# One up-projection in float32r, an identity product behind the transposes, the words ahead of com, and com's rows on other partitions by two queues

## The chip, the cores and the metric

The kernel runs on one core of a Trainium2 chip. The metric is device time in microseconds, the median of the runs. TensorE (PE) multiplies, VectorE (DVE), ScalarE (ACT) and GpSimd (POOL) do the rest, SyncE (SP) issues transfers; they talk through semaphores. The profile is of one execution.

## The reference

A residual stream x of 32 sequences, 32 tokens, 128 features goes through four layers. All numbers are float32.

```python
x = x + (zX * lap_x(x) + zY * lap_y(x) + zR * x * (1 - x))          # L0, second differences in both axes
x = x + (einsum('bnh,boh->bno', x, W[subject]) + bias[subject])      # L1, one of 8 matrices per sequence
# L2: feed-forward, with a common rank-16 correction and one of 8 experts' rank-16 corrections
h = relu(x @ wi.T + 2 * (x @ cwi_a.T) @ cwi_b.T + 2 * (x @ Ea[e].T) @ Eb[e].T)
x = x + (h @ wo.T + 2 * (h @ cwo_a.T) @ cwo_b.T + 2 * (h @ Fa[e].T) @ Fb[e].T)
# L3: scores tanh(x @ W1 + b1) @ v, a softmax over one of three masks, pooled rows divided by the mask's count
x = x + pooled
```

## The kernel before

**Layout.** Features lie on the 128 partitions and tokens along the rows. The 1024 tokens are 8 groups of 128. The first two layers work in parts of 2, 2 and 4 groups (`PARTS`), the feed-forward in two chunks of 512 tokens, and what follows it in steps of 4, 2 and 2 groups (`STEPS`).

**The common correction.** `com` holds the rank-16 matrices and the subjects' biases in 16 rows of 1408 numbers. The rest of its 128 partitions is zero, so that matmuls may run over all of them. GpSimd zeroes half of its columns in four pieces, VectorE the other half in one; `com_zeroed` counts to five. Then SyncE's queue brings the rows, between `second` and `wsub` (line 229). ScalarE writes `twice` from it, and TensorE multiplies: the bias product (`hot` picks each sequence's subject), four "wi products" (line 987) that start PS_WI, and four `common_out` products for PS_WO. The input weights are added to PS_WI by an identity product (line 997), 4 blocks of 128 columns, each a float32 matmul that the profile shows as two instructions. ScalarE and VectorE then split PS_WI in `wih` and `wil`.

**Float32r and splits.** Large products run in float32r: each operand is the sum of a high part (a float32r cast) and a low part (operand minus high). Three products, high by high, low by high and high by low, stand for one (`products`). `down` of the first chunk and `up` multiply in float32.

**The first layers of a part.** VectorE and GpSimd make `x1` of neighbour sums and second differences (on TensorE); ScalarE and GpSimd gather each sequence's matrix from `wsub` into `wb`, at a place read from `words`, packed expert numbers that VectorE makes of `prod`; `load_words` reads two at a time into registers. `subject_rows` multiplies, ScalarE copies the rows to `y`, `turn_rows` transposes them, and VectorE adds `x1b` for `x2h` and `x2`. `high_products(0)` multiplies x2h and wih.

**The end of the feed-forward.** `to_mid` and `to_out` multiply the hidden values; VectorE's `pick_mid` keeps the expert's rows of `mid` with a mask; `up(n)` multiplies them by the experts' output matrices into the same bank as `to_out`, and `add_x3` reads that. Behind the first chunk come the second chunk's blocks, its `down` in float32r (`high_down`, `low_down`), and `lora`, which reads `lowh` and `lowl`.

**What sets the order.** Each engine's program is written out by hand, in order, in its own function; nothing is scheduled. Waits are on semaphores alone.

Of the kernel before, what the change touches and what calls it, by code (L numbers as in the profile page):

```python
# [5 lines left out]
F32R = mybir.dt.float32r  # L6
# [7 lines left out]
P = 128  # L14
# [15 lines left out]
def columns(**widths):  # L30
# [28 lines left out]
    "wi_done", "wi_ready", "wih_ready", "wil_ready", "b1h_ready", "b1l_ready", "a2h_ready", "a2l_ready",  # L59
    "a1h_ready", "a1l_ready",  # L60
    "wo_done", "wo_ready", "woh_ready", "wol_ready",
# [7 lines left out]
def program(nc, first, x_t, second, x_next, late, w_subject, common, w_in, b_in, w_out, pool_in, out):  # L69
    with ExitStack() as ctx:  # L70
# [48 lines left out]
        wo, woh, wol = sb("wo", [P, K * D]), sb("woh", [P, K * D], F32R), sb("wol", [P, K * D], F32R)  # L119
        a1h, a1l = sb("a1h", [P, E * R], F32R), sb("a1l", [P, E * R], F32R)  # L120
        a2h, a2l = sb("a2h", [P, K * E * R], F32R), sb("a2l", [P, K * E * R], F32R)

# [101 lines left out]
        @block.sync  # L224
        def _(sp):
            sp.dma_start(x[0], by_batch(x_t)).then_inc(s["d_x0"], 16)
            sp.dma_start(second_sb[:], second).then_inc(s["d_second"], 16)
            sp.wait_ge(s["com_zeroed"], 5)
            sp.dma_start(com[0:P:P // COMMON_ROWS], common).then_inc(s["d_common"], 16)
            sp.dma_start(wsub[:], w_subject).then_inc(s["d_wsub"], 16)  # L230
            sp.dma_start(x1_sb[:], x_next).then_inc(s["d_x1"], 16)
            sp.dma_start(win[:], w_in).then_inc(s["d_win"], 16)
            sp.dma_start(bin_[:], b_in).then_inc(s["d_bin"], 16)
            sp.dma_start(late_sb[:], by_batch(late)).then_inc(s["d_late"], 16)
            sp.dma_start(wout[:], w_out).then_inc(s["d_wout"], 16)
            sp.dma_start(pin[:], pool_in).then_inc(s["d_pool"], 16)

            store(sp, 0, 4)
            store(sp, 4, STEP_2)
            sp.wait_ge(s["d_out"], 16 * 3)  # L240

        @block.gpsimd
        def _(pool):
# [59 lines left out]
            pool.wait_ge(s["a1h_ready"], 1)  # L303
            pool.tensor_tensor(a1l[:], win[:, W_IN["a"]], f32(a1h[:]), ALU.subtract).then_inc(s["a1l_ready"], 1)

            pool.wait_ge(s["type_ready"], 2)
# [19 lines left out]
        def _(act):  # L326
# [62 lines left out]

            act.dma_start(first_sb[:], first).then_inc(s["d_first"], 16)  # L390
            act.wait_ge(s["warm_ready"], 1)
            act.activation(warmed[:], warm[:], ACT.Tanh)
            act.wait_ge(s["d_common"], 16)
            act.activation(twice[:], com[:, COMMON["wi_a"]], ACT.Copy, scale=ALPHA).then_inc(s["twice_ready"], 1)
            word = dict(enumerate(load_words(act, 0, 2)))
            act.wait_ge(s["bias_done"], 1)
# [4 lines left out]
            copy_rows(0)  # L401
            gather(8, 10)
            split_wi(0)
            split_wi(1)
            gather(10, 16)
            copy_rows(1)
# [15 lines left out]
            gather(28, 32)  # L422
            act.copy(a1h[:], win[:, W_IN["a"]]).then_inc(s["a1h_ready"], 1)
            copy_rows(2)
            split_x2(0)
            split_x2(1)
            split_low(2)
            relu(1, 0)
# [18 lines left out]
        def _(dve):  # L447
# [178 lines left out]
            def finish(*gs):  # L626
# [11 lines left out]
            dve.wait_ge(s["d_first"], 16)  # L638
            dve.scalar_tensor_tensor(out=centre[:], in0=zY, scalar=-2.0, in1=zR, op0=ALU.mult, op1=ALU.add)\
                .then_inc(s["centre_ready"], 1)  # L640
            dve.tensor_tensor(prod[:], subjects[0:1], powers[0:1], ALU.mult).then_inc(s["prod_ready"], 1)
            outer_neighbours(0)
            dve.wait_ge(s["prod_ready"], 1)
            with nc.allow_low_precision(reason="multiples of D below 2 ** 24 of it are exact in float32"):
                dve.tensor_reduce(words[:], prod[:].rearrange("p (w k) -> p w k", k=WORD), AX.X, ALU.add)\
                    .then_inc(s["words_ready"], 1)
            scale_neighbours(0)
            scale_second(0)
# [45 lines left out]
            pick_mid(0)  # L694
            split_x2(2)
            pick_low(2)

# [35 lines left out]
        def _(pe):  # L733
# [27 lines left out]
            def common_out(k):  # L761

                wo_a = com[:, COMMON["wo_a"]]
                return pe.matmul(PS_WO[:, D * k:D * (k + 1)], wo_a[:, P * k:P * (k + 1)], com[:, COMMON["wo_b"]],
                                 start=True, stop=True)

            def subject_rows(i, *gs):
# [144 lines left out]
            def to_out(n, k):  # L912
# [7 lines left out]
                          k == 0, False), vl_ready=(s["hl_ready"], K * c + k + 1))  # L920

            def up(n):
                pe.wait_ge(s["mid_ready"], n + 1)
# [56 lines left out]
            keep_warm(0, 1)  # L980
            pe.wait_ge(s["d_common"], 16)
            pe.wait_ge(s["hot_ready"], 1)
# [12 lines left out]
            pe.wait_ge(s["d_win"], 16)  # L995
            for cols in by_group(K):
                last = pe.matmul(PS_WI[:, cols], ident, win[:, W_IN["base"]][:, cols], start=False,  # L997
                                 stop=cols.stop == F)
            last.then_inc(s["wi_done"], 1)
            turn_rows(0)  # L1000
            common_out(2)
            common_out(3).then_inc(s["wo_done"], 1)
# [37 lines left out]
            low_block()  # L1040
            up(0)
            bank_of(1, 1)
            x2_products(2, 1)
            bank_of(1, 2)
            x2_products(2, 2)
# [113 lines left out]
```

## Time and profile before

| | |
|---|---|
| median of 3 runs | 50.59 us (50.38 to 51.14) |
| profiled execution, its own time | 50.79 us |
| its span | 48.9 us |
| TensorE busy | 44.5 us (91%), 393 matmuls |
| VectorE busy | 32.2 us (66%) |
| ScalarE busy | 22.8 us (47%) |
| GpSimd busy | 17.6 us (36%) |
| granted TensorE clock | 0.997 of full speed |

The span is the time between the first and the last instruction that the profile holds; the execution's own time is 1.89 us longer. An average share says little about one stage, so stretches and single rows are read below.

### The profile page before, as it was taken

The page shows a single profiled execution, that of the slowest core. Times are in us where ns is not written, and L with a number is a line of the kernel's source. Part 1 is how long each engine was busy: PE and PEld are TensorE (multiplying, and loading weights), DVE is VectorE, ACT ScalarE, POOL GpSimd, SP SyncE. Part 2 cuts the span into 40 slices and gives each one's busy share as a digit, 9 for nine tenths or more (in the row PEclk, how much of TensorE's full clock was granted, in tenths as well). Part 3 has the DMA queues.
Part 4 walks back from the last instruction along what each step waited for, and adds up shares of the span by engine and source line. Part 5 has one row for each costly group of instructions (what it writes and reads, how often), then busy time and mean ns, then how long its engine had stood idle before and what let it go on. Part 6 is the DMA issues. An engine that isn't in the chain of part 4 may idle for free.

```text
span 48.9 us, 1199 instructions
## 1 busy us (share of the span) xinstructions
PE 44.5 (91%) x393; PEld 38.0 (78%) x393; DVE 32.2 (66%) x88; ACT 22.8 (47%) x74; POOL 17.6 (36%) x36
## 2 busy tenths in 40 slices
PE   3999699999999999999999999999999999989600
PEld 3998696957999988886786798678899989959400
DVE  2339989399669599999739499192954460666610
ACT  0910264883379979950406040475592011555600
POOL 5219349935970901702999600000003300040000
PEclk9999999999999999999999999999999999999998
DMA  0396999940000000000000000000000000000091
GB/s 0 95 221 208 382 345 362 403 180 22 0 0 0 0 0 0 0 0 0 7 7 0 0 13 0 0 0 0 0 0 0 0 0 0 0 0 13 0 362 67
DMA packets 1910, 3.28 MB, mean 67 GB/s; under 512 B 224, under 2 KB 1120, under 8 KB 1904
## 3 DMA queue, kind: packets, MB, share of 16 engines
q1 hardware_dynamic: 1616, 2.99, 18.2%
q10 hardware_dynamic: 288, 0.22, 1.3%
q8 instruction: 3, 0.05, 0.4%
q14 instruction: 3, 0.02, 0.1%
HBM read 2.69 MB, written 0.52 MB: 66 GB/s over the span
## 4 chain that ended last, share of the span: by engine, by line
PE 79%; DMA 7%; DVE 3%; issue 2%; ACT 2%; DVEq 1%; ACTq 0%
PE bank L737 15%; PE bank L738 14%; PE bank L745 11%; DMA com<-common 7%; PE bank L777 5%; PE bank L925 4%; PE bank L972 3%; PE bank L758 3%; PE bank L797 3%; PE bank L839 2%; PE bank L852 2%; PE bank L997 2%; PE bank L987 2%; PE bank L940 2%; PE bank L846 2%; PE bank L910 2%
## 5 line engine op out<-in xcount | busy, mean ns | idle before, releaser
L558 DVE SCALAR_TENSOR_TENSOR hl<-bank,hh 128x512 fp32r<-128x512 f32 x8 | 5.3, 686 | 2.5 <-ACT hh L357 2.5
L357 ACT ACTIVATE hh<-bank 128x512 fp32r<-128x512 f32 x8 | 4.8, 600 | 3.5 <-PE bank L745 3.4
L267 POOL TENSOR_TENSOR part<-e,rden 128x128 f32<-128x128 f32 (+1 forms) x2 | 0.7, 348 | 14.7 <-DVE rden L618 14.7
L332 ACT COPY wb<-wsub 128x128 f32 x26 | 6.0, 300 | 0.0
L750 PE MATMUL bank<-const-float32-0.0 128*128 128x128 f32 x16 | 3.7, 411 | 0.8 <-PEq L1150 0.8
L737 PE MATMUL bank<-hh,woh 128*128 128x256 f32 (+1 forms) x12 | 4.0, 336 | 0.0
L737 PE MATMUL bank<-hh,a2h 128*128 128x256 f32 (+1 forms) x12 | 4.0, 333 | 0.0
L750 PEld LDWEIGHTS bank<-const-float32-0.0 128*128 128x128 f32 x16 | 3.4, 313 | 0.7 <-issue 0.7
L745 PE MATMUL bank<-hl,woh 128*128 128x256 f32 (+1 forms) x12 | 3.8, 320 | 0.0
L738 PE MATMUL bank<-hh,a2l 128*128 128x256 f32 (+1 forms) x12 | 3.8, 319 | 0.0
L738 PE MATMUL bank<-hh,wol 128*128 128x256 f32 (+1 forms) x12 | 3.8, 319 | 0.0
L251 POOL TENSOR_TENSOR rest<-centre,grow 128x256 f32<-128x256 f32 (+1 forms) x3 | 2.6, 854 | 2.4 <-DVE along L461 2.3
L737 PE MATMUL bank<-lowh,b1h 128*128 128x512 f32 x8 | 3.3, 414 | 0.0
L337 ACT COPY y<-bank 128x256 f32<-128x256 f32 (+1 forms) x3 | 1.3, 444 | 4.0 <-PE bank L777 4.0
L745 PE MATMUL bank<-lowl,b1h 128*128 128x512 f32 x8 | 3.1, 391 | 0.0
L738 PE MATMUL bank<-lowh,b1l 128*128 128x512 f32 x8 | 3.1, 390 | 0.0
L353 ACT CAST lowh<-low 128x256 fp32r<-128x256 f32 (+1 forms) x3 | 1.4, 477 | 3.4 <-DVE low L542 3.4
L261 POOL TENSOR_TENSOR x1b<-x,bias 128x256 f32<-128x256 f32 (+1 forms) x2 | 1.7, 834 | 3.3 <-DVE x L498 2.4
L362 ACT ACTIVATE attn<-bank,pin 128x64 f32<-128x64 f32 (+1 forms) x3 | 1.0, 331 | 3.7 <-PE bank L940 3.7
L745 PE MATMUL bank<-hl,a2h 128*128 128x256 f32 (+1 forms) x9 | 2.7, 295 | 0.0
L378 ACT ACTIVATE e<-masked,below 128x32 f32<-128x32 f32 x6 | 1.9, 311 | 1.6 <-DVE below L594 1.6
L777 PE MATMUL bank<-wb,x 128*32 128x128 f32 x64 | 2.5, 278 | 0.1
(134 smaller groups left out, 121.4 us busy)
## 6 DMA issues: line engine op xcount, KB each, us to landing
wout<-w_out SPq DMA_DIRECT2D x1, 576.0 KB, 6.3
wsub<-w_subject SPq DMA_DIRECT2D x1, 512.0 KB, 4.3
win<-w_in SPq DMA_DIRECT2D x1, 320.0 KB, 4.5
bin_<-b_in SPq DMA_DIRECT2D x1, 256.0 KB, 4.9
late_sb<-late SPq DMA_DIRECT2D x1, 256.0 KB, 5.4
out<-res SPq DMA_DIRECT2D x1, 256.0 KB, 2.0
x_sb<-x_next SPq DMA_DIRECT2D x1, 192.0 KB, 4.2
pin<-pool_in SPq DMA_DIRECT2D x1, 146.0 KB, 6.3
```

What stands on the lines that cost most here:

```text
L251: pool.tensor_tensor(rest[:, bs], over_batch(centre[:, bs]), grow[:, bs], ALU.subtract)\
L261: pool.tensor_tensor(x1b[:, bs], x1[:, bs], over_batch(bias[:, bs]), ALU.add).then_inc(s["x1b_ready"], 1)
L332: act.copy(wb[:, b], wsub[:, bass.ds(at, D)]).then_inc(s["wb_ready"], 1)
L357: act.activation(hh[:, c, k], PS_HID[K * c + k][:], ACT.Relu).then_inc(s["hh_ready"], 1)
L378: act.activation(e[:, g], masked[:, g], ACT.Exp, bias=below[:, g:g + 1], accum_out=esum[:, g:g + 1]).then_inc(s["e_ready"], 1)
L558: dve.scalar_tensor_tensor(out=hl[:, c, k], in0=PS_HID[K * c + k][:], scalar=0.0, in1=f32(hh[:, c, k]), op0=ALU.max, op1=ALU.subtract).the ...
L737: pe.matmul(o, wh, vh, start=start, stop=False)
L738: pe.matmul(o, wl, vh, start=False, stop=False)
L745: return [pe.matmul(o, wh, vl, start=False, stop=stop) for o, wh, wl, vh, vl, start, stop in which]
L750: pe.matmul(PS_WARM[where][:, 0:P], zeros, zeros, start=True, stop=True)
L777: last = pe.matmul(PS_ROWS[i][S * q:S * (q + 1), D * g:D * (g + 1)], x1[:, b], wb[:, b], start=True, stop=True)
L925: last = pe.matmul(STEPS[n]["out"][:, gs], wout[:, W_OUT["b"]], mid[:, step_tokens(STEPS[n])][:, gs], start=False, stop=gs.stop == P * STE ...
```

## The change

1. `first_up` takes the place of `up(0)`: three float32r products on 512 columns. For it ScalarE casts `b2h` and `midh`, GpSimd subtracts for `b2l`, VectorE for `midl`. It stands one block later in TensorE's order.
2. The identity product's fourth block goes behind `turn_rows(0)`, and `wi_done` with it. ScalarE gathers one more matrix ahead of its wih copies.
3. ScalarE loads the first words ahead of its wait for com, VectorE makes them ahead of `centre`.
4. Com's 16 rows go to partitions 0, 4, ..., 28 and 64, 68, ..., 92 instead of 0, 8, ..., 120. SyncE's queue brings the first eight and ScalarE's the others, and readers wait for 32. The `row` column, by which `hot` is made, says the new places.

Semaphore and tile declarations that only name the new things are left out at the first "...".

```diff
...
@@ -118,6 +118,8 @@
         wih, wil = sb("wih", [P, F], F32R), sb("wil", [P, F], F32R)
         wo, woh, wol = sb("wo", [P, K * D]), sb("woh", [P, K * D], F32R), sb("wol", [P, K * D], F32R)
         a1h, a1l = sb("a1h", [P, E * R], F32R), sb("a1l", [P, E * R], F32R)
+        b2h, b2l = sb("b2h", [P, D], F32R), sb("b2l", [P, D], F32R)
+        midh, midl = sb("midh", [P, T], F32R), sb("midl", [P, T], F32R)
         a2h, a2l = sb("a2h", [P, K * E * R], F32R), sb("a2l", [P, K * E * R], F32R)
 
         low, lowh, lowl = sb("low", [P, NC * T]), sb("lowh", [P, NC * T], F32R), sb("lowl", [P, NC * T], F32R)
...
@@ -226,7 +228,7 @@
             sp.dma_start(x[0], by_batch(x_t)).then_inc(s["d_x0"], 16)
             sp.dma_start(second_sb[:], second).then_inc(s["d_second"], 16)
             sp.wait_ge(s["com_zeroed"], 5)
-            sp.dma_start(com[0:P:P // COMMON_ROWS], common).then_inc(s["d_common"], 16)
+            sp.dma_start(com[0:P // 4:4], common[0:COMMON_ROWS // 2]).then_inc(s["d_common"], 16)
             sp.dma_start(wsub[:], w_subject).then_inc(s["d_wsub"], 16)
             sp.dma_start(x1_sb[:], x_next).then_inc(s["d_x1"], 16)
             sp.dma_start(win[:], w_in).then_inc(s["d_win"], 16)
...
@@ -302,6 +304,8 @@
             add_bias(2)
             pool.wait_ge(s["a1h_ready"], 1)
             pool.tensor_tensor(a1l[:], win[:, W_IN["a"]], f32(a1h[:]), ALU.subtract).then_inc(s["a1l_ready"], 1)
+            pool.wait_ge(s["b2h_ready"], 1)
+            pool.tensor_tensor(b2l[:], wout[:, W_OUT["b"]], f32(b2h[:]), ALU.subtract).then_inc(s["b2l_ready"], 1)
 
             pool.wait_ge(s["type_ready"], 2)
             pool.wait_ge(s["d_pool"], 16)
...
@@ -388,21 +392,23 @@
                 act.copy(res[:, g:g + 2], rows.rearrange("p (g d) -> p g d", d=D)).then_inc(s["res_copied"], 1)
 
             act.dma_start(first_sb[:], first).then_inc(s["d_first"], 16)
+            act.wait_ge(s["com_zeroed"], 5)
+            act.dma_start(com[P // 2:3 * P // 4:4], common[COMMON_ROWS // 2:COMMON_ROWS]).then_inc(s["d_common"], 16)
             act.wait_ge(s["warm_ready"], 1)
             act.activation(warmed[:], warm[:], ACT.Tanh)
-            act.wait_ge(s["d_common"], 16)
+            word = dict(enumerate(load_words(act, 0, 2)))
+            act.wait_ge(s["d_common"], 32)
             act.activation(twice[:], com[:, COMMON["wi_a"]], ACT.Copy, scale=ALPHA).then_inc(s["twice_ready"], 1)
-            word = dict(enumerate(load_words(act, 0, 2)))
             act.wait_ge(s["bias_done"], 1)
             act.copy(bias[:], PS_BIAS[:, 0:B]).then_inc(s["bias_ready"], 1)
             act.wait_ge(s["d_wsub"], 16)
             gather(0, 8)
             word |= dict(enumerate(load_words(act, 2, 4), 2))
             copy_rows(0)
-            gather(8, 10)
+            gather(8, 11)
             split_wi(0)
             split_wi(1)
-            gather(10, 16)
+            gather(11, 16)
             copy_rows(1)
             act.wait_ge(s["d_bin"], 16)
             act.copy(b1h[:], bin_[:]).then_inc(s["b1h_ready"], 1)
...
@@ -421,9 +427,12 @@
             relu(0, 3)
             gather(28, 32)
             act.copy(a1h[:], win[:, W_IN["a"]]).then_inc(s["a1h_ready"], 1)
+            act.copy(b2h[:], wout[:, W_OUT["b"]]).then_inc(s["b2h_ready"], 1)
             copy_rows(2)
             split_x2(0)
             split_x2(1)
+            act.wait_ge(s["mid_ready"], 1)
+            act.copy(midh[:], mid[:, 0:T]).then_inc(s["midh_ready"], 1)
             split_low(2)
             relu(1, 0)
             relu(1, 1)
...
@@ -636,14 +645,14 @@
             dve.wait_ge(s["d_x0"], 16)
             inner_neighbours(0)
             dve.wait_ge(s["d_first"], 16)
-            dve.scalar_tensor_tensor(out=centre[:], in0=zY, scalar=-2.0, in1=zR, op0=ALU.mult, op1=ALU.add)\
-                .then_inc(s["centre_ready"], 1)
             dve.tensor_tensor(prod[:], subjects[0:1], powers[0:1], ALU.mult).then_inc(s["prod_ready"], 1)
             outer_neighbours(0)
             dve.wait_ge(s["prod_ready"], 1)
             with nc.allow_low_precision(reason="multiples of D below 2 ** 24 of it are exact in float32"):
                 dve.tensor_reduce(words[:], prod[:].rearrange("p (w k) -> p w k", k=WORD), AX.X, ALU.add)\
                     .then_inc(s["words_ready"], 1)
+            dve.scalar_tensor_tensor(out=centre[:], in0=zY, scalar=-2.0, in1=zR, op0=ALU.mult, op1=ALU.add)\
+                .then_inc(s["centre_ready"], 1)
             scale_neighbours(0)
             scale_second(0)
             add_up(0)
...
@@ -693,6 +702,8 @@
             add_last_x2(1)
             pick_mid(0)
             split_x2(2)
+            dve.wait_ge(s["midh_ready"], 1)
+            dve.tensor_tensor(midl[:], mid[:, 0:T], f32(midh[:]), ALU.subtract).then_inc(s["midl_ready"], 1)
             pick_low(2)
 
             count = pin[:, POOL["count"]]
...
@@ -764,6 +775,12 @@
                 return pe.matmul(PS_WO[:, D * k:D * (k + 1)], wo_a[:, P * k:P * (k + 1)], com[:, COMMON["wo_b"]],
                                  start=True, stop=True)
 
+            def add_base(*ks):
+                for k in ks:
+                    cols = slice(P * k, P * (k + 1))
+                    last = pe.matmul(PS_WI[:, cols], ident, win[:, W_IN["base"]][:, cols], start=False, stop=k == K - 1)
+                return last
+
             def subject_rows(i, *gs):
 
                 g0, n = PARTS[i]
...
@@ -919,6 +936,15 @@
                 products((STEPS[n]["out"][:, 0:w], woh[:, ks], wol[:, ks], hh[:, c, k, cols], hl[:, c, k, cols],
                           k == 0, False), vl_ready=(s["hl_ready"], K * c + k + 1))
 
+            def first_up():
+
+                pe.wait_ge(s["b2h_ready"], 1)
+                pe.wait_ge(s["b2l_ready"], 1)
+                pe.wait_ge(s["midh_ready"], 1)
+                (last,) = products((STEPS[0]["out"][:], b2h[:], b2l[:], midh[:], midl[:], False, True),
+                                   vl_ready=(s["midl_ready"], 1))
+                last.then_inc(s["out_done"], 1)
+
             def up(n):
                 pe.wait_ge(s["mid_ready"], n + 1)
                 for gs in by_group(STEPS[n]["n"]):
...
@@ -978,7 +1004,7 @@
             pe.wait_ge(s["d_second"], 16)
             second_difference(0)
             keep_warm(0, 1)
-            pe.wait_ge(s["d_common"], 16)
+            pe.wait_ge(s["d_common"], 32)
             pe.wait_ge(s["hot_ready"], 1)
             pe.matmul(PS_BIAS[:, 0:B], com[:, COMMON["bias"]], hot[:], start=True, stop=True)\
                 .then_inc(s["bias_done"], 1)
...
@@ -993,11 +1019,9 @@
             pe.wait_ge(s["x1_ready"], 1)
             subject_rows(0, 0, 1)
             pe.wait_ge(s["d_win"], 16)
-            for cols in by_group(K):
-                last = pe.matmul(PS_WI[:, cols], ident, win[:, W_IN["base"]][:, cols], start=False,
-                                 stop=cols.stop == F)
-            last.then_inc(s["wi_done"], 1)
+            add_base(0, 1, 2)
             turn_rows(0)
+            add_base(3).then_inc(s["wi_done"], 1)
             common_out(2)
             common_out(3).then_inc(s["wo_done"], 1)
             high_products(0)
...
@@ -1038,9 +1062,9 @@
             high_down()
             low_down()
             low_block()
-            up(0)
             bank_of(1, 1)
             x2_products(2, 1)
+            first_up()
             bank_of(1, 2)
             x2_products(2, 2)
             lora(2, 0)
...
@@ -1129,7 +1152,7 @@
 
     arrays = {
         "first": side(everywhere(condB_zX), everywhere(condB_zY), everywhere(condB_zR), bits(everywhere(itok_B_0_7)),
-                      bits(kinds), bits(power), np.where(row % gap, -1, row // gap)[:, None].astype(f32), (row // R)[:, None].astype(f32)),
+                      bits(kinds), bits(power), np.where(row % 64 % 4 + row % 64 // 32, -1, row % 64 // 4 + row // 64 * (COMMON_ROWS // 2))[:, None].astype(f32), (row // R)[:, None].astype(f32)),
         "x_t": x_t[:, :TU],
         "second": second,
         "x_next": side(x_t[:, TU:2 * TU], np.eye(P, dtype=f32)),
```

**TensorE, first part's wi and transposes.** Before, from the second differences of part 1 to the second subject rows:

```order
L758 MATMUL bank<-x_sb,second_sb 128x128 x2
L777 MATMUL bank<-wb,x 32x128 x8
L997 MATMUL bank<-win,x_sb 128x128 x4
L786 MATMUL bank<-x_sb,y 128x128 x2
L764 MATMUL bank<-com 128x128 x2
L839 MATMUL bank<-x2h,wih 128x256 x4
```

And now:

```order
L769 MATMUL bank<-x_sb,second_sb 128x128 x2
L794 MATMUL bank<-wb,x 32x128 x8
L781 MATMUL bank<-win,x_sb 128x128 x3
L803 MATMUL bank<-x_sb,y 128x128 x2
L781 MATMUL bank<-win,x_sb 128x128
L775 MATMUL bank<-com 128x128 x2
L856 MATMUL bank<-x2h,wih 128x256 x4
```

Three identity blocks stand ahead of the two transposes (line 786 before, 803 now) and one behind.

**ScalarE, its first instructions.** Before:

```order
L390 DMA first_sb<-first 128x170
L392 ACT_TABLE_LOAD
L392 ACTIVATE warmed<-warm 128x1 [waits warm_ready]
L394 ACTIVATE twice<-com 128x128 [waits d_common]
L210 TENSOR_LOAD words [waits words_ready]
L210 ISA x4
L397 COPY bias<-bank 128x32 [waits bias_done]
```

And now:

```order
L394 DMA first_sb<-first 128x170
L396 DMA com<-common 8x1408 [waits com_zeroed]
L398 ACT_TABLE_LOAD
L398 ACTIVATE warmed<-warm 128x1 [waits warm_ready]
L212 TENSOR_LOAD words [waits words_ready]
L212 ISA x4
L401 ACTIVATE twice<-com 128x128 [waits d_common]
L403 COPY bias<-bank 128x32 [waits bias_done]
```

A transfer with a wait for the zeroing stands in the second place, and the words' load ahead of twice.

**TensorE, behind the first chunk.** The rows begin inside the second chunk's first block (x2 by wi), its down (a1) stands next. Before:

```order
L738 MATMUL bank<-x2h,wil 128x512
L737 MATMUL bank<-x2h,a1h 128x512
L738 MATMUL bank<-x2h,a1l 128x512
L817 MATMUL bank<-x2l,a1h 128x512
L827 MATMUL bank<-x2l,wih 128x512
L925 MATMUL bank<-mid,wout 128x128 x4
L737 MATMUL bank<-x2h,wih 128x512
L738 MATMUL bank<-x2h,wil 128x512
L745 MATMUL bank<-x2l,wih 128x512
L737 MATMUL bank<-x2h,wih 128x512
```

And now:

```order
L749 MATMUL bank<-x2h,wil 128x512
L748 MATMUL bank<-x2h,a1h 128x512
L749 MATMUL bank<-x2h,a1l 128x512
L834 MATMUL bank<-x2l,a1h 128x512
L844 MATMUL bank<-x2l,wih 128x512
L748 MATMUL bank<-x2h,wih 128x512
L749 MATMUL bank<-x2h,wil 128x512
L756 MATMUL bank<-x2l,wih 128x512
L748 MATMUL bank<-midh,b2h 128x512
L749 MATMUL bank<-midh,b2l 128x512
L756 MATMUL bank<-midl,b2h 128x512
```

Four float32 products (eight instructions) give way to three float32r products, behind the next block instead of ahead of it.

## Rows read from the trace of the kernel before

**Rows 1.** Table of stretches: length, busy us of each engine (instructions), clock, DMA share, GB/s.

```profile
5.30:11.09 5.79, 5.61 (x53) 4.80 (x54) 4.75 (x14) 3.67 (x15) 3.35 (x9) 1.00 0.90 325
...
11.09:42.50 31.41, 31.41 (x243) 26.73 (x244) 21.97 (x55) 15.23 (x49) 10.79 (x15) 1.00 0.01 2
```

**Rows 2.** Chain that ended last, front: start us, us, what.

```profile
1.63 3.62 DMA com<-common
...
5.71 1.09 PE bank L987 x8
...
8.42 1.10 PE bank L997 x8
...
10.24 0.74 PE bank L839 x4
```

**Rows 3.** Timeline, VectorE and GpSimd: start, us, instruction [idle before <-who ended it].

```profile
3.57 0.60 DVE L639 SCALAR_TENSOR_TENSOR centre<-first_sb 128x32 f32<-128x32 f32 x1
...
4.09 0.17 DVE L641 TENSOR_TENSOR prod<-first_sb 1x32 f32<-1x32 int32 x1
...
4.11 0.42 POOL L278 TENSOR_SCALAR hot<-first_sb 128x32 f32<-128x32 int32 x1
...
4.30 0.17 DVE L645 TENSOR_REDUCE words<-prod 1x4 int32<-1x32 f32 x1
```

**Rows 4.** Line 210, words' load on ScalarE: duration ns min/median/max, first and last start.

```profile
L210 ACTq TENSOR_LOAD <-words x2: 508/600/692, 5.3 to 7.6; - x2
```

**Rows 5.** Timeline, ScalarE and VectorE, 5 to 10 us.

```profile
5.28 0.31 ACT L394 ACTIVATE twice<-com 128x128 f32<-128x128 f32 x1 [2.61 <-DMA com<-common]
...
6.51 0.19 ACT L397 COPY bias<-bank 128x32 f32<-128x32 f32 x1 [0.92 <-PE bank L983]
...
6.70 1.19 ACT L332 COPY wb<-wsub 128x128 f32 x5
...
9.54 0.65 ACT L349 CAST wih<-bank 128x256 fp32r<-128x256 f32 x2
...
9.76 0.42 DVE L510 TENSOR_TENSOR x2h<-bank,x1b 128x256 fp32r<-128x256 f32 x1 [0.74 <-PE bank L786]
```

**Rows 6.** Table of stretches while com is under way and after.

```profile
3.40:4.80 1.40, 1.40 (x10) 1.28 (x8) 1.40 (x7) 0.00 (x0) 1.35 (x3) 1.00 0.61 169
...
4.80:5.80 1.00, 0.57 (x4) 0.46 (x4) 0.97 (x4) 0.31 (x1) 0.50 (x1) 1.00 0.99 384
```

**Rows 7.** Timeline, SyncE's queue: two issues behind com.

```profile
2.23 0.57 SPq L230 DMA_DIRECT2D wsub<-w_subject  x1
...
2.85 0.43 SPq L231 DMA_DIRECT2D x_sb<-x_next  x1
```

**Rows 8.** DMA issues: queue, KB each, us to landing.

```profile
wsub<-w_subject SPq DMA_DIRECT2D x1, 512.0 KB, 4.3
...
x_sb<-x_next SPq DMA_DIRECT2D x1, 192.0 KB, 4.2
...
second_sb<-second SPq DMA_DIRECT2D x1, 64.0 KB, 2.4
```

**Rows 9.** Timeline, TensorE around up(0).

```profile
28.09 1.05 PE L925 MATMUL bank<-mid,wout 128*128 128x128 f32 x8
...
29.21 0.39 PE L738 MATMUL bank<-x2h,wil 128*128 128x512 f32 x1
...
29.44 0.39 PE L745 MATMUL bank<-x2l,wih 128*128 128x512 f32 x1
```

**Rows 10.** Timeline, ScalarE and VectorE around low of the second chunk.

```profile
28.05 0.69 DVE L542 TENSOR_TENSOR low<-bank,expert 128x512 f32<-128x512 f32 x1 [0.66 <-PE bank L817]
...
28.78 0.62 ACT L353 CAST lowh<-low 128x512 fp32r<-128x512 f32 x1 [2.30 <-DVE low L542]
```

**Rows 11.** Timeline, ScalarE's y of part 2 and GpSimd's a1l.

```profile
23.75 0.59 ACT L337 COPY y<-bank 128x512 f32<-128x512 f32 x1 [2.28 <-PE bank L777]
...
23.89 0.46 POOL L304 TENSOR_TENSOR a1l<-win,a1h 128x128 fp32r<-128x128 f32 x1
```

More of the change, by code:

```diff
@@ L59 @@
     "wi_done", "wi_ready", "wih_ready", "wil_ready", "b1h_ready", "b1l_ready", "a2h_ready", "a2l_ready",
-    "a1h_ready", "a1l_ready",
+    "a1h_ready", "a1l_ready", "b2h_ready", "b2l_ready", "midh_ready", "midl_ready",
     "wo_done", "wo_ready", "woh_ready", "wol_ready",
@@ L1114 @@
     row = np.arange(P)
-    gap = P // COMMON_ROWS
     second = np.zeros((D, D), f32)
```

## The prediction

> **What bounds the kernel now.** I read the table of stretches first. TensorE is busy in every one of the 31.41 us from 11.09 to 42.50, at full granted clock, and for 5.61 of the 5.79 us before that [rows 1]; ahead of 5.30 it has ballast and one small group of products. So a change counts if it makes TensorE's front begin sooner or wait less before 11.09, or if it takes products out of the solid stretch. The chain of waits says the same: com's transfer holds 3.62 us of it, and then it is TensorE up to 10.98, with one gap ahead of the high products at 10.24 [rows 2]. Which wait ends last at each step of that front is read from the engines' own rows [rows 3, 5] and from the transfers [rows 6 to 8].
>
> **Words early.** On ScalarE the words' load stands between twice and the bias copy. Its first instruction takes 508 or 692 ns [rows 4]; the whole holds ScalarE from 5.28, where twice starts, to 6.51, though the bias product had ended at 5.71 [rows 2, 5]. In the changed program the load stands ahead of the wait for com. The words come sooner too: centre held VectorE from 3.57 until prod began at 4.09, 0.52 us, so the words, ready at 4.30+0.17 = 4.47, come at 3.95 [rows 3]. The load takes 1.2 us (5.28 to 6.47), or 1.0 with the shorter first instruction, so it ends at 4.95 to 5.15; twice (0.31 us) then ends at 5.25 to 5.5 instead of 5.59, if com is there. Centre ends near 4.5 instead of 4.17. Its reader on GpSimd stands behind hot, which ends at 4.53 [rows 3], and this cover makes it free; without it the price would be 0.3 us on GpSimd, off TensorE's path.
>
> **Com's rows.** Com's 88 KB land 3.62 us after their issue, the 64 KB issued just before them after 2.4 us [rows 2, 8]. From 3.4 to 4.8 us, while com is under way, the transfers move 169 GB/s with the engines busy 0.61 of the time, and 384 GB/s at 0.99 right after [rows 6]. The queue loses (384-169)*1.4 = 301 KB there, which is 0.78 us at 384 GB/s. That is the most by which the transfers behind com, wsub and x_next, can come sooner; they land at 2.23+4.3 = 6.53 and 2.85+4.2 = 7.05 [rows 7, 8]. Sixteen rows eight partitions apart become sixteen rows four apart, eight by SyncE's queue and eight by ScalarE's, both issued near 1.63, when the zeroing is done. No row shows such a transfer. Com's landing is bounded by 4.0 (1.63 plus the 2.4 of the 64 KB) and by 6.5 (the 1.2 us in excess of that 2.4 paid twice). I take 4.6 to 4.9, nearer the fast end, because the transfer behind it runs at the full rate as soon as com is through. Of the 0.78 us, half, 0.4, goes to wsub and x_next.
>
> The transfers ran at 169 GB/s while com's rows were written [rows 6]. The Trainium skill (SBUF — State Buffer, "Door 1: The DMA port swizzle") says that four bits of a partition's number pick one of 16 ports. By that rule rows 8 partitions apart meet on 8 of them, and the new rows take one port each, so that the landing would be at the fast end. The same notes have a rule that speaks against the change (DMA: Bandwidth & Descriptors, "Why a DMA increments its semaphore by 16 and not by 1"): the number of engines that carry a transfer is the largest up to 16 that divides its rows, and both queues take the lowest-numbered ones; by it each half would use the same 8 engines, and the outcome would lean to case C below.
>
> What TensorE gets of it: the wi products, at 5.71 in the chain [rows 2], come 0.05 us behind twice's end, at 5.3 to 5.55; I take 0.25 us sooner. The second differences of part 1 end half a microsecond behind x_next's landing today, and with 0.4 us off that landing they aren't what is late. ScalarE's gathers start at 6.70, behind bias at 6.51 [rows 5]; bias goes before 6 now and wsub is there at about 6.1. So the 0.25 us lasts to the identity product at 8.42.
>
> **Identity product moved.** Its four parts take 1.10 us, one 0.27 [rows 2]. With three ahead of the two transposes instead of four, VectorE's x2h, at 9.76 after VectorE idled 0.74 us for the transposes [rows 5], comes 0.27 sooner, with the 0.25 above at 9.25. The product itself ends behind the transposes (0.2 us), at 9.52-0.25+0.2 = 9.5, so ScalarE's wih copies start at 9.5 as now (9.54 [rows 5]). The additional gather in front of them costs 0.22 (five take 1.19 us [rows 5]) and ends before. The high products need x2h (9.7) and the first half of wih (9.9); they start near 9.95 instead of 10.24, the second half (10.2) meets their third, and they end near 10.7 instead of 10.98. x1, two steps behind x2h on VectorE, is 0.5 sooner, so the 0.11 us from 10.98 to 11.09 goes as well. **Front: 0.4 us.** Its ends are 0.15 (com's landing unchanged) and 0.5 (both steps, 0.25 and 0.27, kept in full).
>
> **After 11.09** TensorE is solid, and its feeders read its own results, so they shift with it; the late transfers are in long before their readers. What is gained is kept.
>
> **up(0) in float32r.** Eight matmuls on 128 columns and the first product behind them stand from 28.09 to 29.21, where the second product behind them starts: 1.12 us. The products on 512 columns start 0.23 apart [rows 9]; three of them and the one behind make 4*0.23 = 0.92. **0.20 us off, all of it on the path.**
>
> **The added splits.** b2h takes ScalarE 0.31 us, as twice does with 128x128 [rows 5], ahead of an idle of 2.28 us. b2l takes GpSimd 0.46 us, as a1l [rows 11], in front of the pen rows, for which TensorE asks only behind lora(2,1). midh takes 0.62, as lowh, and starts near 26.7, inside the 2.30 us of idle before lowh [rows 10]. midl takes VectorE 0.69, as low, just where it idles 0.66 us before low [rows 10], so low is late by 0.03, or by 0.15 if GpSimd disturbs. lora(2,0) starts 5*0.23 behind 29.21, at 30.37 [rows 9], and lowh is there at 29.40 [rows 10]. **Nothing**; without these covers midl would cost 0.7 us on VectorE.
>
> **Sum.** 0.40 + 0.20 = 0.60 us. The span goes from 48.9 to 48.3 and the profiled execution from 50.79, 1.89 more than its span, to 50.2. It lies 0.2 above the median of the runs, 50.59, so the median goes to **50.0 us**.
>
> **The rivals.** *B: the rows were not slow for their places.* Com lands at 5.25 as before, and twice, the wi products, wsub and x_next stay where they are. Left are the identity product, 0.15 us because wih then is the last to come, and up's 0.20: 50.25 us. For it: the slow stretch may be the source's. Against: it ends with com.
>
> *C, the slower side: each half is carried by fewer engines,* so that two slow rows stand behind each other. The excess of 1.2 us [rows 2, 8] is paid twice: com at 6.5, twice at 6.8, wi products 1.15 us later. TensorE makes that up nowhere; against it stand 0.35 us from B's two gains, so it is 0.8 slower, 51.4 us. It decides from a landing of about 5.6 us, where it has eaten those 0.35. For it: eight rows per queue. Against: the engines were idle for 0.39 of the slow stretch [rows 6].
>
> *D: the front shrinks by all it can and more.* 0.5, up's 0.2, and 0.3 more, if the switch between product kinds that cost 29.21-28.09-8*0.11 is one of several that I count as busy time: 49.6 us. For it: records of busy time hide short waits. Against: none of those switches is touched but one.
>
> *E: midl is late.* If midh waits or GpSimd holds VectorE's reads, low slips past the 0.97 us of slack at lora(2,0). Price 0.2 us, 50.2.
>
> **Chances.** Forecast 0.54, B 0.24, C 0.07, D 0.11, E 0.04. The range of 49.5 to 50.7 takes in D, both ends of the front and B with the runs' scatter, and leaves out C and the tails. About 2%, here 1.0 us, is what a measurement of this kernel can tell from no change. Faster by more than that, under 49.58, is D's better half and a tail of the forecast: 0.13. Slower by more, over 51.6, is the far part of C: 0.04. Within: 0.83.
>
> **What would show it.** Com lands by 4.9 (B 5.25, C beyond 5.6), and 3.4 to 4.8 us move far more than 169 GB/s. Twice starts near 5.0, right behind the words; bias is copied before 6; the wi products start by 5.5; x2h is written near 9.25 and the high products start right behind the first wih, near 9.95. Behind the second chunk's second block stand three products 0.23 apart, and no idle of TensorE between them and lora(2,0). The prediction is wrong if x_next, wih or x1 comes last where I have TensorE busy, or if the solid stretch opens at a VectorE result.

## The result and the profile after

The changed kernel takes 51.16 us, the kernel before 50.82 (medians of 22 runs each); the ratio is 1.0057, with an interval of 1.0031 to 1.0083. It is 0.3 us slower where I forecast 0.6 us faster. The ratio leaves disturbed executions out and the medians hold them, so they lie a little further apart than it. Every ratio in this document is within 2% of 1, and kernels are told apart by their intervals alone.

The profiled execution took 50.94 us, its span is 49.1. The table of stretches, cut at com's landing and at the second subject rows, answers to [rows 1]:

```profile
5.98:11.59 5.61, 5.46 (x56) 4.75 (x60) 4.42 (x13) 3.70 (x15) 3.27 (x9) 1.00 0.90 313
11.59:42.70 31.11, 31.11 (x238) 26.29 (x239) 22.68 (x55) 16.01 (x51) 11.60 (x16) 1.00 0.01 3
```

TensorE is solid from 11.59 instead of 11.09 us: the front is 0.50 us longer. The solid stretch, up to the last wait for VectorE, is 31.11 us; the same piece of before (11.09 to 42.47 by its chain) is 31.38. So 0.50 was lost and 0.27 gained. The chain, front part [rows 2]:

```profile
1.64 4.35 DMA com<-common
...
6.44 1.09 PE bank L1013 x8
...
8.42 0.57 PE bank L794 x16
...
11.59 0.60 PE bank L794 x16
```

Com lands at 5.98 instead of 5.25, and all that follows is late by that or a little less. Stretches while com is under way [rows 6]; the issues on both queues; and landings, issue to landing last [rows 7, 8]:

```profile
3.40:4.80 1.40, 1.40 (x9) 1.40 (x8) 1.40 (x6) 1.23 (x2) 1.23 (x3) 1.00 0.44 91
4.80:5.80 1.00, 0.39 (x3) 0.19 (x2) 0.89 (x3) 0.00 (x0) 0.60 (x1) 1.00 0.93 363
```

```profile
1.62 1.49 ACTq L396 DMA_DIRECT2D com<-common  x1
1.64 0.76 SPq L231 DMA_DIRECT2D com<-common  x1
2.45 0.39 SPq L232 DMA_DIRECT2D wsub<-w_subject  x1
2.89 0.59 SPq L233 DMA_DIRECT2D x_sb<-x_next  x1
...
3.52 1.72 SPq L234 DMA_DIRECT2D win<-w_in  x1
```

```profile
wsub<-w_subject SPq DMA_DIRECT2D x1, 512.0 KB, 4.7
...
x_sb<-x_next SPq DMA_DIRECT2D x1, 192.0 KB, 4.7
```

The transfers move 91 GB/s at 0.44 from 3.4 to 4.8 us, where it was 169 at 0.61. ScalarE's issue of its half takes 1.49 us, SyncE's 0.76 where the whole took 0.55, and win's, behind them, 1.72. x_next, issued at 2.89, lands at 7.6 instead of 7.05, wsub at 2.45+4.7 = 7.15 instead of 6.53.

VectorE at the start [rows 3], then ScalarE and VectorE [rows 5]:

```profile
3.65 0.60 DVE L648 TENSOR_TENSOR prod<-first_sb 1x32 f32<-1x32 int32 x1
...
4.28 0.17 DVE L652 TENSOR_REDUCE words<-prod 1x4 int32<-1x32 f32 x1
4.38 0.20 DVE L654 SCALAR_TENSOR_TENSOR centre<-first_sb 128x32 f32<-128x32 f32 x1
```

```profile
6.00 0.31 ACT L401 ACTIVATE twice<-com 128x128 f32<-128x128 f32 x1 [1.37 <-DMA com<-common]
...
6.47 0.18 ACT L403 COPY bias<-bank 128x32 f32<-128x32 f32 x1 [0.16 <-PE bank L1009]
...
10.14 0.42 DVE L519 TENSOR_TENSOR x2h<-bank,x1b 128x256 fp32r<-128x256 f32 x1 [0.61 <-PE bank L803]
...
10.36 0.65 ACT L353 CAST wih<-bank 128x256 fp32r<-128x256 f32 x2 [0.16 <-PE bank L781]
```

Prod stands where centre stood, and it is prod that now takes 0.60 us; centre, behind it, takes 0.20. The words end at 4.45, as before. Twice waits for com, and bias is copied at 6.47. X2h and wih, for which the high products ask, start at 10.14 and 10.36, where they stood at 9.76 and 9.54. TensorE around up, and the splits with low [rows 9, 10]:

```profile
29.25 0.40 PE L748 MATMUL bank<-midh,b2h 128*128 128x512 f32 x1
...
29.71 0.39 PE L756 MATMUL bank<-midl,b2h 128*128 128x512 f32 x1
29.94 0.39 PE L748 MATMUL bank<-x2h,wih 128*128 128x512 f32 x1
```

```profile
27.84 0.89 DVE L706 TENSOR_TENSOR midl<-mid,midh 128x512 fp32r<-128x512 f32 x1
...
28.65 0.68 DVE L551 TENSOR_TENSOR low<-bank,expert 128x512 f32<-128x512 f32 x1
...
29.37 0.62 ACT L357 CAST lowh<-low 128x512 fp32r<-128x512 f32 x1 [1.56 <-DVE low L551]
```

The first and the last of the three products start 2*0.23 apart, and the next follows at the same pace. midl took 0.89 us, more than the 0.69 to 0.81 I priced, and low starts without a gap. lowh is there at 29.99, its reader starts at 30.62.

### The profile page after: what moved, and what is told of

It is laid out like the page before. It is cut to its first block, busy times and chain, and to the rows that moved or that the text cites. A ratio compares the mean times of both kernels' runs of the same rounds, so it can differ in the third digit from the quotient of the medians.

```text
span 49.1 us, 1195 instructions
## 1 busy us (share of the span) xinstructions
PE 44.4 (90%) x388; PEld 37.9 (77%) x388; DVE 33.1 (67%) x89; ACT 23.6 (48%) x76; POOL 18.3 (37%) x37
## 4 chain that ended last, share of the span: by engine, by line
PE 80%; DMA 9%; DVE 3%; issue 1%; ACT 1%; DVEq 1%
PE bank L748 15%; PE bank L749 14%; PE bank L756 12%; DMA com<-common 9%; PE bank L794 4%; PE bank L998 3%; PE bank L769 3%; PE bank L814 3%; PE bank L856 2%; PE bank L869 2%; PE bank L1013 2%; PE bank L781 2%; PE bank L966 2%; PE bank L803 2%; PE bank L863 2%; PE bank L951 2%
```

## The experiments

Each run is timed against the kernel before on the same chip. Theory H says that eight rows per transfer are carried by half of the DMA engines and that this makes com late; the rivals are the rows' places, the second queue, and the moved words.

**Com's transfer as before, all else changed** (`old_com`).

```diff
-            sp.dma_start(com[0:P // 4:4], common[0:COMMON_ROWS // 2]).then_inc(s["d_common"], 16)
+            sp.dma_start(com[0:P:P // COMMON_ROWS], common).then_inc(s["d_common"], 16)
...
-            act.dma_start(com[P // 2:3 * P // 4:4], common[COMMON_ROWS // 2:COMMON_ROWS]).then_inc(s["d_common"], 16)
```

> The changed kernel with com's transfer alone as before (16 rows 8 partitions apart, one transfer on SyncE's queue, waited for at 16); up(0), the identity product and the early words stay changed. Theory H (each half of com is carried by half of the DMA engines, and the first row of each is slow): com lands at 5.25 again, and the other three parts give what they are worth, 0.2 from up(0) and 0.1 to 0.3 from the front: 0.35 to 0.5 us faster than the kernel before, a ratio of 0.990 to 0.993. Rival W (moving the words or the identity product did the harm, com's later landing is a by-product of ScalarE's order): no faster than before, ratio 1.00 or above.

Ratio 0.9972 (0.9940 to 1.0004). The interval doesn't touch that of the whole change: com's transfer costs 0.85%, 0.43 us. The other parts give less than I expected.

**Com's new transfer alone** (`only_com`; the same lines, the other way round, in the kernel before).

> The kernel before with com's new rows and two queues alone. Theory H: com lands near 6.0 us, TensorE's front starts 0.7 later and nothing gives it back: 0.6 to 0.8 us slower, ratio 1.012 to 1.016. Rival W: com lands near 5.25 and the time is within 0.2 us of before.

Ratio 1.0054 (1.0004 to 1.0105). Slower, by less than the 1.012 to 1.016 that theory H said.

**up(0) alone** (`only_up`).

```diff
-            up(0)
             bank_of(1, 1)
             x2_products(2, 1)
+            first_up()
```

> The kernel before with up(0) in float32r behind the next block, and its splits, alone. From the prediction: 1.12 us of TensorE become 0.92, nothing waits: 0.20 us faster, ratio 0.996. Rival: the splits on VectorE make low late; then an idle of TensorE shows before lora(2,0) and the ratio is 1.00 or above.

Ratio 0.9962 (0.9930 to 0.9994), 0.19 us: the size that was forecast.

**The identity product alone** (`only_ident`).

```diff
+            add_base(0, 1, 2)
             turn_rows(0)
+            add_base(3).then_inc(s["wi_done"], 1)
...
-            gather(8, 10)
+            gather(8, 11)
```

> The kernel before with the identity product's fourth block behind the transposes, and one more gather ahead of the wih copies, alone. From the prediction: x2h 0.27 us sooner, wih 0.1 to 0.2 later, the high products start 0.1 to 0.2 sooner: ratio 0.996 to 0.998. Rival: wih is the last to come and moves as much as x2h gains, ratio 1.000 to 1.003.

Ratio 0.9918 (0.9872 to 0.9965): 0.18 to 0.65 us, the 0.1 to 0.2 us expected or more. What the profiles show of it lies between the first and the second subject rows of the chain, in the kernel before, in `old_com` and in `only_ident` itself:

```profile
7.75 0.67 PE bank L777 x16
...
11.09 0.64 PE bank L777 x16
```

```profile
7.95 0.57 PE bank L792 x16
...
11.09 0.58 PE bank L792 x16
```

```profile
7.45 0.67 PE bank L783 x16
...
10.79 0.57 PE bank L783 x16
```

The distance is 3.34 us before, 3.14 in `old_com`, but 3.34 again in `only_ident`. The first subject rows, which stand in it, take 0.57 or 0.67 us in kernels of both kinds (0.57 in `only_words` too). Read behind them, from the identity product to the second subject rows, it is 2.66 to 2.73 us in four kernels with all four blocks ahead and 2.57 to 2.65 in those with one behind: about 0.1 us. The rest of the single ratio these profiles don't show; com landed at 5.01 us in this one, by the same transfer that landed at 5.25 before.

**The words alone** (`only_words`).

```diff
+            word = dict(enumerate(load_words(act, 0, 2)))
             act.wait_ge(s["d_common"], 16)
             act.activation(twice[:], com[:, COMMON["wi_a"]], ACT.Copy, scale=ALPHA).then_inc(s["twice_ready"], 1)
-            word = dict(enumerate(load_words(act, 0, 2)))
```

> The kernel before with the words early alone (VectorE makes them ahead of centre, ScalarE loads them ahead of its wait for com). Prediction's mechanism: twice no later, bias copied 0.6 us sooner, nothing on TensorE's path depends on it while com lands at 5 us or later: ratio 0.996 to 1.000. Rival W2 (the ratios so far leave a loss of about 0.9% for it: the three parts together 0.997, up alone 0.996, the identity product alone 0.992): the order of ScalarE or VectorE in front makes wi, wb or x1 late: ratio 1.005 to 1.01.

Ratio 1.0029 (0.9987 to 1.0071), between the two expectations and not told apart from no change. Its timeline, TensorE and ScalarE:

```profile
5.16 0.41 PE L983 MATMUL bank<-hot,com 128*128 128x32 f32 x2
...
5.47 0.31 ACT L395 ACTIVATE twice<-com 128x128 f32<-128x128 f32 x1 [2.80 <-DMA com<-common]
...
5.83 1.16 PE L987 MATMUL bank<-com,twice 128*128 128x128 f32 x8 [0.26 <-ACT twice L395]
```

Com was there when the bias product started at 5.16, but ScalarE came out of the words' load only at 5.47, and the wi products waited for twice until 5.83, 0.26 us of TensorE's idle. With com late, as in the whole change, that wait is hidden.

**Old places, still two halves of eight rows** (`halves_by_8`).

```diff
-            sp.dma_start(com[0:P // 4:4], common[0:COMMON_ROWS // 2]).then_inc(s["d_common"], 16)
+            sp.dma_start(com[0:P // 2:8], common[0:COMMON_ROWS // 2]).then_inc(s["d_common"], 16)
...
-            act.dma_start(com[P // 2:3 * P // 4:4], common[COMMON_ROWS // 2:COMMON_ROWS]).then_inc(s["d_common"], 16)
+            act.dma_start(com[P // 2:P:8], common[COMMON_ROWS // 2:COMMON_ROWS]).then_inc(s["d_common"], 16)
```

> The changed kernel with com's rows on the old partitions (8 apart), still in two halves of eight rows by two queues. Theory H (the halves do it, not the places): com lands near 6, the ratio to before stays at 1.005 or so. Rival P (the places do it: rows 4 apart in each half are slow): com lands near 5.3, ratio 0.997 as in the kernel with the old transfer.

**Both halves on SyncE's queue** (`one_queue`).

> The changed kernel with both halves of com on SyncE's queue, one behind the other. Theory H (each half has half of the engines, and it is this that is slow): com lands near 6 again, ratio 1.005. Rival Q (ScalarE's issue, which took 1.49 us where SyncE's took 0.55 before, is what comes late): com lands near 5.3, ratio 0.997; the issue of wsub is then 0.6 us later, which shows in its landing.

**One transfer of 16 rows, 4 apart** (`one_by_4`; `com[0:P // 2:4]` from all of `common`).

> The changed kernel with com in one transfer of 16 rows on SyncE's queue, on partitions 0, 4, ..., 60. Theory H: a transfer of 16 rows is carried by all engines wherever the rows go, com lands near 5.25, ratio 0.997 like the old transfer. Rival P: the landing moves with the places, by 0.3 us or more in either direction.

Ratios 1.0032 (0.9976 to 1.0089), 1.0033 (0.9981 to 1.0084) and 0.9933 (0.9893 to 0.9974). Neither old places nor one queue brings the 0.997 of the whole transfer, and one transfer to new places has it. All three carry the early words; in `halves_by_8`, where com landed at 4.61 us, the wi products waited 0.43 us for twice, behind the words' load. The first two can't be told from no change, so the next four were made without the words.

**up(0) and the identity product** (`up_ident`), then the same with one transfer 4 apart (`up_ident_by_4`), with halves of eight rows 8 apart by two queues (`up_ident_halves_8`), and with halves of the columns, 16 rows each, by two queues (`up_ident_columns`):

```diff
+            sp.dma_start(com[0:P:P // COMMON_ROWS, 0:N_COMMON // 2], common[:, 0:N_COMMON // 2]).then_inc(s["d_common"], 16)
...
+            act.dma_start(com[0:P:P // COMMON_ROWS, N_COMMON // 2:], common[:, N_COMMON // 2:]).then_inc(s["d_common"], 16)
```

> The kernel before with up(0) and the identity product alone, no words early, com as before. Theory V (the early words cost time: their load ends after com's landing and holds twice): the two gains add up, 0.2 + 0.3 to 0.4 us: ratio 0.988 to 0.992, better than 0.997 with the early words. Rival (the early words cost nothing, and the 0.992 of the identity product alone was scatter): ratio 0.996 to 0.997.

> The same with com in one transfer of 16 rows to partitions 0, 4, ..., 60. Com landed at 5.50, 5.74, 5.98 and 6.03 us in the four profiles with rows 4 apart, at 4.61 to 5.45 in the six with rows 8 apart. Theory P (the places do it): com lands at 5.5 or later once more, and the ratio is 0.3 to 1% above that of rows 8 apart. Rival (those landings are scatter between executions): com lands near 5.1 and the ratios agree.

> The same with com in two halves of eight rows, 8 partitions apart, by two queues. Theory P: the landing is that of rows 8 apart, near 5 us or sooner, and with no words ahead of twice the wi products follow at once: ratio as up_ident, 0.988 to 0.992. Theory H (eight rows per queue are slow): com at 5.5 or later, ratio 0.3 to 1% above up_ident.

> The same with com in two halves of its columns, 16 rows each, 8 partitions apart, by two queues. If a row's length is what makes a slow engine late (rows of 5632 B took 0.2 to 1.9 us each), shorter rows land sooner: com near 4.6, ratio 0.3 to 0.5% below up_ident. If ScalarE's issue (1.2 to 1.5 us against 0.55) costs what the shorter rows give, it is the same.

| kernel | ratio | interval |
|---|---|---|
| up_ident | 0.9939 | 0.9891 to 0.9987 |
| up_ident_by_4 | 0.9945 | 0.9898 to 0.9992 |
| up_ident_halves_8 | 1.0047 | 0.9991 to 1.0103 |
| up_ident_columns | 0.9935 | 0.9881 to 0.9989 |

One transfer does as well with rows 4 apart as 8 apart, and a second queue costs nothing when each half has 16 rows; eight rows per transfer cost 1.1%, 0.55 us. The interval of `up_ident_halves_8` meets that of `up_ident_by_4` alone, by 0.0001. All kernels with eight-row transfers lie at 1.003 or above, and all with 16-row ones below 1, `only_words` (1.0029) apart. The rows' places, which the landings of single profiles had suggested, fall as the cause. The ratio of `up_ident` itself lies between its two expectations.

The first half of theory H, half of the engines, is shown by what the traces hold of each transfer. Of com's rows never more than 8 were under way at once in five of the six kernels with eight-row transfers (9, for 3 ns at a time, in `only_com`), and 11 to 15 in all others. And com's semaphore was written 16 times for a transfer of 16 rows, 32 times for two of them, but 18 times for two of eight rows and 36 for four. In the changed kernel each of SyncE's eight rows is followed, within 3 ns of its end, by one of ScalarE's. So either half went through eight engines, and in the changed kernel they were the same eight.

The second half, that com is late by this, isn't shown. Com landed at 5.10 us in `up_ident_halves_8` and at 4.61 in `halves_by_8`, sooner than the 5.25 of the kernel before. In the first of them it is win that is on the chain:

```profile
3.88 4.77 DMA win<-w_in
8.69 0.94 PE bank L781 x6
```

SyncE issued win there at 3.88 us, since its issues of wsub and x_next took 0.66 and 0.74 us instead of 0.57 and 0.43. The identity product began 0.78 us behind the subject rows (7.91 to 8.69) where it began 0.67 behind them in the kernel before, so this wait explains some 0.1 us of the 0.55. In the kernels with 16-row transfers win's issue began at 3.32 or 3.33, in those with eight-row ones at 3.36 to 4.33. The issues on ScalarE differ too, first with halves of the rows, then with halves of the columns:

```profile
1.62 1.16 ACTq L396 DMA_DIRECT2D com<-common  x1
```

```profile
1.62 0.58 ACTq L396 DMA_DIRECT2D com<-common  x1
```

Both move 44 KB; the one with eight rows takes twice as long to issue.

**Four transfers of eight half rows** (`four_pieces`), and **all 16 rows twice, the second time to a spare tile** (`rows_doubled`).

```diff
+            sp.dma_start(com[0:P // 2:8, 0:N_COMMON // 2], common[0:COMMON_ROWS // 2, 0:N_COMMON // 2]).then_inc(s["d_common"], 16)
...
+            act.dma_start(spare[0:P:P // COMMON_ROWS], common).then_inc(s["d_common"], 16)
```

> up(0) and the identity product, com in four transfers of eight half rows (two on each queue), 8 partitions apart. Theory H (eight rows per transfer, so half of the engines carry all of com, whatever the length of a piece): ratio 1.002 to 1.007, like the two halves of rows (1.0047). Rival L (a row of 5632 B is too long a piece, shorter ones are harmless): ratio near that of the halves of columns, 0.9935.

> up(0) and the identity product, com by SyncE's queue as before, and the same 16 rows once more by ScalarE's queue to a spare tile that nobody reads; readers of com wait for both. The output doesn't change. Every engine then carries two rows, as each of eight does with the halves of rows. Theory H (what costs is that an engine carries two rows): as slow as the halves, ratio 1.002 to 1.007. Rival E (what costs is that the engines are loaded unevenly, or ScalarE's long issue): the doubled rows cost only their bytes, 88 KB at 384 GB/s, 0.23 us: ratio near 0.998.

Ratios 1.0090 (1.0052 to 1.0129) and 0.9950 (0.9910 to 0.9990). Shorter pieces don't help, so it isn't a row's length. In `rows_doubled` com's readers wait for both transfers, every engine carries two rows, and this costs nothing that can be told. So theory H fails in the form in which two rows on an engine are what costs. What is left is the eight rows of a transfer: that the other eight engines carry none of them, or the longer issues. ScalarE's two issues in `four_pieces`:

```profile
1.62 1.16 ACTq L397 DMA_DIRECT2D com<-common  x1
2.81 0.58 ACTq L398 DMA_DIRECT2D com<-common  x1
```

The second can start only at 2.81, and com, which landed 2.86 us after it, at 5.67, is on the chain with both.

**More ballast on TensorE** (`columns_warm`; `keep_warm(0, 3)` for `keep_warm(0, 1)` in `up_ident_columns`).

> up(0), the identity product and com in two halves of its columns, with two more ballast products of TensorE ahead of its wait for com. Theory: TensorE's idle of about 0.5 us ahead of com's first reader is what at times leaves its products at 0.23 us instead of 0.14 for some microseconds afterwards; with ballast there the wi products take 1.09 us, and the slowest of the runs stay under 52 us; median as without it or 0.1 to 0.3 us less, ratio 0.990 to 0.994. Rival: the ballast delays the bias product and nothing else changes, ratio 0.994 to 0.998.

Ratio 0.9955 (0.9900 to 1.0010), slowest run 51.48 against 52.74. No gain in the comparison, and twelve runs don't settle whether the slowest ones are rarer. The theory that idle time brings the slow products fails on the traces, as the last section shows.

## Why the prediction was wrong

*Com's rows.* This step failed, and with it the sum: "I take 4.6 to 4.9, nearer the fast end, because the transfer behind it runs at the full rate as soon as com is through." Com landed at 5.98, and wsub and x_next 0.6 later instead of 0.4 sooner. I had taken com's slowness for its places. In halves of eight rows the new places are no better than the old (the whole change 1.0057, `halves_by_8` 1.0032), in one transfer neither (`up_ident_by_4`). My case C had a half carried by fewer engines, which is what happened, at a chance of 0.07 and a loss of 0.8 us; measured are 0.43 us (`old_com` against the whole change) and 0.55 (`up_ident_halves_8` against `up_ident`). It had the price by a wrong step, the excess paid twice: in the changed kernel no engine had two slow rows, but at most one of 1.4 to 1.9 us and one of 0.21 to 0.35. The row that I held against it, engines idle for 0.39 of the stretch [rows 6], decides nothing: the busy share there is 0.44 in the changed kernel, 0.75 in `halves_by_8`, and 0.56 in `up_ident_by_4` with its 16 rows. The Trainium skill (DMA: Bandwidth & Descriptors, "Why a DMA increments its semaphore by 16 and not by 1") has the number of engines follow from the number of rows, up to 16. By that rule eight rows go to eight engines in either half. The traces agree, with at most 8 rows of com under way at once in the changed kernel and 14 in the kernel before. The port rule that I cited beside it (SBUF — State Buffer, "Door 1: The DMA port swizzle") has the new places reach 16 ports and those of `halves_by_8` eight. The two ratios, 1.0057 and 1.0032 with intervals that overlap, show no gain from that.

*Words early.* This step failed too: "centre held VectorE from 3.57 until prod began at 4.09, 0.52 us", so that the words would come at 3.95. They came at 4.45. The 0.60 us goes with the place, not with centre: prod takes it there and centre takes 0.20 behind it. So the load ends later than my 4.95 to 5.15, and where com is early it holds twice (`only_words`: com read at 5.16, twice at 5.47). I had expected 0.25 us at the wi products from it and com together; it is nought or a small loss.

*Identity product.* The direction holds. The profiles show about 0.1 us of it behind the first subject rows, against 0.15 to 0.27 forecast; the single kernel's ratio allows 0.18 to 0.65.

*up(0).* As forecast: 0.20, measured 0.19. In the solid stretch 0.27 is gained; read in the same way it is 0.22 in `only_up` and 0.05 in `only_ident`, so what goes beyond up comes with the identity product.

*The splits.* Free, as forecast, by thinner cover than I had: midl took 0.89 us beside GpSimd's pen.

*After 11.09.* What the front lost was kept too: 0.50 less 0.27 is the span's 0.23.

Added up: com 0.43 to 0.55 lost, up 0.2 and the identity product 0.1 to 0.15 gained leave about 0.1 to 0.25 us slower, and a loss by the words, which isn't shown, would make up the rest of the 0.3 measured: `old_com`, with them, stands at 0.9972, `up_ident`, the same without them, at 0.9939, 0.17 us apart, with intervals that overlap. Open is whether eight rows cost their time by the engines' uneven load or by the long issues, and through which transfer: in the changed kernel's profile com came last, in that of `up_ident_halves_8` win.

## What to carry to other kernels

Where com's transfer of 16 rows was split into transfers of eight, the kernel lost about 1%; split by its columns, or left whole, it lost nothing. If such a transfer must be split, try the columns. Among the fastest here are the parts that take work from TensorE's path, `up_ident` and `up_ident_columns`, 0.6% faster than the kernel before and 1.2% faster than the changed one. Before an instruction is moved ahead to save another's duration, ask whether the duration belongs to the instruction or to the place: the first to read a fresh tile may be the one that is slow wherever it stands.

## What the runs showed of the hardware

Com landed anywhere from 4.58 (`up_ident`) to 5.45 us (`old_com`) by the same transfer, so one profile says little of a landing; only times over many runs told the arrangements apart.

Transfers of eight rows went through eight engines, in the changed kernel the same eight for both queues: there at most 8 of com's 16 rows were under way at once, in the kernel before 14.

TensorE starts at the lower of its two clock levels and goes over to the upper one at a time that differs widely. The 14 ballast products at the start take 3.23 to 3.33 us in the profiled executions, 0.23 or 0.24 each, where the wi products, of the same shape, take 0.14 in the changed kernel. Here is the front of `only_com`, then that of the changed kernel:

```profile
3.88 1.06 PE L760 MATMUL bank<-x_sb,second_sb 128*128 128x128 f32 x4
4.74 0.63 PE L752 MATMUL bank<-const-float32-0.0 128*128 128x128 f32 x2
5.55 0.64 PE L985 MATMUL bank<-hot,com 128*128 128x32 f32 x2 [0.17 <-DMA com<-common]
6.00 2.06 PE L989 MATMUL bank<-com,twice 128*128 128x128 f32 x8
```

```profile
3.89 1.08 PE L769 MATMUL bank<-x_sb,second_sb 128*128 128x128 f32 x4
4.76 0.42 PE L761 MATMUL bank<-const-float32-0.0 128*128 128x128 f32 x2
6.03 0.41 PE L1009 MATMUL bank<-hot,com 128*128 128x32 f32 x2 [0.84 <-DMA com<-common]
6.37 1.16 PE L1013 MATMUL bank<-com,twice 128*128 128x128 f32 x8
```

In `up_ident_halves_8` the wi products were in part slow, so some of what its profile shows later than 5.2 us may be the clock's doing and not the transfers'.
